# Token scales spread through memory instead of by TensorE, first scalings later, last stores from two queues

### What does this kernel compute?

```python
def act_quant(x):
    scale = 127.0 / jnp.clip(jnp.max(jnp.abs(x), axis=-1, keepdims=True), 1e-05, None)
    return jnp.clip(jnp.round(x * scale), -128.0, 127.0) / scale

# x (64, 128, 512), cond (64, 128), norm_w (512, 128), up_w (4096, 512), down_w (512, 2048), all float32
scale = cond @ norm_w.T + 1.0
ms = jnp.mean(x * x, axis=-1, keepdims=True)
h = x * (scale[:, None, :] * jax.lax.rsqrt(ms + EPS))
u = h @ up_w.T
val, gate = jnp.split(u, 2, axis=-1)
h = val * jax.nn.gelu(gate, approximate=False)
hq = act_quant(h)                     # one scale for each token
wq = weight_quant(down_w)             # -1, 0 or 1 times one scale
return hq @ wq.T + x
```

### What was edited?

The scales of groups 2 to 14 are stored to a scratch in memory (`store_scales`, one DMA of 512 separate floats) and loaded back with a broadcast to 128 partitions (`load_scales`); the four transposes remain for groups 0, 1 and 15. In SyncE's order the store stands ahead of `turn_sums`, the load behind it. `quant_scale` of those groups reads the SBUF tile `tok_scale` and not the PSUM bank; the scaling and rounding of hidden unit 0 move from the end of the group before into unit 0, behind `value2`. The last group's final matmuls go token tile by token tile over the last four hidden blocks, and its stores are split between SyncE and ScalarE.

```diff
@@ -70,6 +70,7 @@
     upw_c = up_w.rearrange("(h c j p) d -> h c p j d", h=2, j=2, p=P)
     downw_t = down_w.rearrange("(t p) f -> t p f", p=P)
     ws_dram = nc.dram_tensor("ws_scratch", [NU, P, STREAM * BLK], F16).ap()
+    stok_dram = nc.dram_tensor("stok_scratch", [2, NT], F32).ap()
     scale_dram = nc.dram_tensor("scale_scratch", [NBATCH, D], F32).ap()
 
     with ExitStack() as ctx:
@@ -108,6 +109,7 @@
         msq = sb("msq", [P, 4], F32)
         rstd = sb("rstd", [P, 4], F32)
         rms_consts = sb("rms_consts", [P, 3, 4], F32)
+        tok_scale = sb("tok_scale", [P, NT], F32)
         smax = sb("smax", [P, 1], F32)
         sone = sb("sone", [P, 2], F32)
         spow = sb("spow", [P, 1], F32)
@@ -261,6 +263,8 @@
         stok_ready = sem("stok_ready")
         ctok_ready = sem("ctok_ready")
         sbc_ready = sem("sbc_ready")
+        stok_stored = sem("stok_stored")
+        tok_scale_loaded = sem("tok_scale_loaded")
         hscaled = sem("hscaled")
         q_ready = sem("q_ready")
         hround = sem("hround")
@@ -358,6 +362,14 @@
 
             return stage16[:, (i * NU + k) * TH:(i * NU + k + 1) * TH]
 
+        def store_last(engine, i):
+
+            half, p = i // 2, i % 2
+            engine.wait_ge(y_ready, TG + i + 1)
+            for b in range(2):
+                engine.dma_start(out_v[(G - 1) * TG + 2 * p + b, half],
+                                 xres[b * HT:(b + 1) * HT, p, half, :]).then_inc(stored, 16)
+
         def batch_scale(first_batch):
             s = scaleT[:, :, bass.ds(first_batch, 2)]
             return s.unsqueeze(3).to_broadcast([P, KD, 2, HT])
@@ -418,13 +430,24 @@
                 sp.wait_ge(wlo_ready, 7 * (c + 1))
                 sp.dma_start(ws_dram[c], wslot(c % 2)).then_inc(ws_stored[c % 2], 16)
 
+            def store_scales(g):
+
+                sp.wait_ge(stok_ready, g + 1)
+                sp.dma_start(stok_dram[g % 2].rearrange("(i p) -> p i", p=P), stok[:, :],
+                             allow_slow_non_contiguous=True).then_inc(stok_stored, 16)
+
+            def load_scales(g):
+
+                sp.wait_ge(stok_stored, 16 * (g - 1))
+                sp.wait_ge(hscaled, NU * g)
+                sp.dma_start(tok_scale[:, :], stok_dram[g % 2:g % 2 + 1, :].to_broadcast([P, NT])).then_inc(
+                    tok_scale_loaded, 16)
+
             def store_group(g):
-                for i in (0, 1, 2, 3) if g in (0, G - 1) else (2, 3, 0, 1):
+                for i in (0, 1, 2, 3) if g == 0 else (2, 3, 0, 1):
                     half, p = i // 2, i % 2
                     if g == 0:
                         sp.wait_ge(y_ready, i + 1)
-                    elif g == G - 1:
-                        sp.wait_ge(y_ready, TG + i + 1)
                     else:
                         sp.wait_ge(d_read, 7 * g - half)
                     for b in range(2):
@@ -522,19 +545,24 @@
             for g in range(2, G - 2):
                 units(g, (g + 1) % 2, True)
                 load_weights((g + 1) * NU, 0)
+                store_scales(g)
                 turn_sums(g + 1, 1, (g + 1) % 2)
+                load_scales(g)
                 load_x(g + 2, 0)
                 store_group(g - 1)
             units(G - 2, 1, True)
             load_weights((G - 1) * NU, 0)
+            store_scales(G - 2)
             turn_sums(G - 1, 1, 1)
+            load_scales(G - 2)
             store_group(G - 3)
             units(G - 1, 0, False)
             store_group(G - 2)
             sp.wait_ge(stored, 128 * (G - 1))
             load_residual(G - 1, 0)
             load_residual(G - 1, 1)
-            store_group(G - 1)
+            store_last(sp, 0)
+            store_last(sp, 2)
             sp.wait_ge(stored, 128 * G)
 
         @block.gpsimd
@@ -1028,6 +1056,8 @@
 
             for u in range(1, NU, 2):
                 round_odd(u)
+            store_last(act, 1)
+            store_last(act, 3)
 
         @block.vector
         def _(dve):
@@ -1109,10 +1139,19 @@
                 dve.tensor_tensor(runmax2[:, :, 0, :], runmax2[:, :, 0, :], runmax2[:, :, 1, :],
                                   ALU.max).then_inc(max_ready, 1)
 
+            def loaded_scales(g):
+
+                return not isinstance(g, int) or 1 < g < G - 1
+
             def quant_scale(g, u):
-                dve.wait_ge(sbc_ready, g + 1)
+                if loaded_scales(g):
+                    dve.wait_ge(tok_scale_loaded, 16 * g - 16)
+                    by = tok_scale[:, :]
+                else:
+                    dve.wait_ge(sbc_ready, min(g, 2) + 1)
+                    by = stat_ps
                 dve.tensor_tensor(two(h_pair(u)), two(h_pair(u)),
-                                  stat_ps.unsqueeze(1).to_broadcast([P, 2, NT]), ALU.mult).then_inc(hscaled, 1)
+                                  by.unsqueeze(1).to_broadcast([P, 2, NT]), ALU.mult).then_inc(hscaled, 1)
 
             def quant_round(g, u, dst):
                 if u == 0 and dst is q and (not isinstance(g, int) or g > 0):
@@ -1133,6 +1172,8 @@
                 dve.wait_ge(mtok_ready, g + 1)
                 dve.reciprocal(minv[:, :], mtok[:, :]).then_inc(minv_ready, 1)
                 dve.wait_ge(minv_ready, g + 1)
+                if not isinstance(g, int) or g > 2:
+                    dve.wait_ge(stok_stored, 16 * g - 32)
                 dve.tensor_scalar(stok[:, :], minv[:, :], QMAX, None, ALU.mult).then_inc(stok_ready, 1)
 
             def output_scales(g):
@@ -1380,8 +1421,8 @@
                 token_scales(g)
                 add_product(g - 1, 5, f_down, 1, 1, after=4)
                 add_product(g - 1, 6, g_down, 1, 0, after=3)
-                quant_scale(g, 0)
                 if not more:
+                    quant_scale(g, 0)
                     quant_round(g, 0, q_last)
                     quant_scale(g, 1)
                 add_product(g - 1, 7, f_down, 0, 1)
@@ -1389,28 +1430,40 @@
 
             def group(g, more):
 
+                late = loaded_scales(g - 1)
                 for u in range(NU):
                     n = g * NU + u
                     if u > 0:
                         glu1(n - 1, u - 1)
-                    quant_round(g - 1, u, q)
+                    if u > 0 or not late:
+                        quant_round(g - 1, u, q)
                     if u > 0:
                         max_step(g, u - 1)
                     value1(n, u)
                     if more:
                         tile_of_unit(g, u)
                     gate2(n, u)
-                    if u < NU - 1:
-                        quant_scale(g - 1, u + 1)
-                    value2(n, u)
+                    if u > 0 or not late:
+                        if u < NU - 1:
+                            quant_scale(g - 1, u + 1)
+                        value2(n, u)
+                    else:
+                        value2(n, u)
+                        quant_scale(g - 1, 0)
+                        quant_round(g - 1, 0, q)
+                        quant_scale(g - 1, 1)
                     glu2(n, u)
 
             between(1)
-            with dve.Fori(0, 6) as r:
-                group(2 * r + 2, True)
-                finish(2 * r + 2)
+            group(2, True)
+            finish(2)
+            with dve.Fori(0, 5) as r:
                 group(2 * r + 3, True)
                 finish(2 * r + 3)
+                group(2 * r + 4, True)
+                finish(2 * r + 4)
+            group(G - 3, True)
+            finish(G - 3)
             group(G - 2, True)
             finish(G - 2)
             group(G - 1, False)
@@ -1626,7 +1679,8 @@
                 down_product(f_down, lambda k: q_sum(k, 0), tern_t1, False)
                 pe.wait_ge(d_read, before + 4)
                 down_product(g_down, lambda k: q_block(k, 1, 1), tern_t4, False)
-                spread_scales(g + 1)
+                if g == G - 2:
+                    spread_scales(g + 1)
                 pe.wait_ge(d_read, before + 5)
                 down_product(f_down, lambda k: q_sum(k, 2), lambda k: tern_block(k, 1, 1), False)
 
@@ -1702,14 +1756,16 @@
             pe.wait_ge(gelu1_ready, G * NU)
             pe.wait_ge(val2_ready, G * NU)
             pe.wait_ge(val1_ready, G * NU)
-            for u in range(NU - 1):
+            for u in range(NU - 2):
                 last_quantised(u)
                 for k in (2 * u, 2 * u + 1):
                     for i in range(TG):
                         last_mm(k, i)
-            last_quantised(NU - 1)
+            last_quantised(NU - 2)
             for i in range(TG):
-                for k in (NF - 2, NF - 1):
+                for k in range(NF - 4, NF):
+                    if i == 0 and k == NF - 2:
+                        last_quantised(NU - 1)
                     last = last_mm(k, i)
                 last.then_inc(down_ready, 1)
 
```

### What did one profiled run look like?

The page is one execution under the profiler, slowest core; times in us unless marked ns, Lnnn a source line. Parts: engine busy times, 40 slices in busy tenths (PEclk is TensorE's granted clock), DMA queues, the critical chain, the costliest instruction groups (busy, mean ns, idle before and its releaser), DMA issues.

```text
span 1464.5 us, 32906 instructions
## 1 busy us (share of the span) xinstructions
PE 1428.6 (98%) x12868; PEld 1263.0 (86%) x12868; DVE 1090.2 (74%) x1491; ACT 705.4 (48%) x1156; POOL 735.5 (50%) x876
## 2 busy tenths in 40 slices
PE   6988999999999999999999999999999999999997
PEld 5877878888888888888888888888888888888885
DVE  7787776777867677786767778677777777777666
ACT  6786653535345353544535354453535535354442
POOL 5674227755455354554545446364545635455340
PEclk9999999999999999999999999999999999999999
DMA  5659796665665766566667556766666476656533
GB/s 152 253 196 261 207 248 173 191 191 176 186 189 176 211 193 158 184 188 198 189 185 203 164 184 190 199 190 168 199 181 194 146 212 191 177 174 188 165 109 87
DMA packets 175575, 271.75 MB, mean 186 GB/s; under 512 B 125249, under 2 KB 125825, under 8 KB 158401
## 3 DMA queue, kind: packets, MB, share of 16 engines
q1 hardware_dynamic: 175344, 269.65, 62.6%
q10 hardware_dynamic: 80, 0.03, 0.0%
HBM read 212.63 MB, written 27.39 MB: 164 GB/s over the span
## 4 chain that ended last, share of the span: by engine, by line
PE 82%; DVE 5%; issue 4%; DMA 2%; POOL 1%; ACT 1%; SPq 1%; DVEq 0%; POOLq 0%; ACTq 0%
PE banks L1454 68%; PE banks L1604 12%; PE banks L1428 1%; PE banks L1593 1%; DMA xin<-in_x_dram 1%; DVE wwin L1053 1%; DMA wwin<-ws_scratch 1%; DVE runmax L1105 1%; DVE h L1114 1%; DVE h L1094 0%; DMA hT<-tern 0%; DVE wres L1053 0%; DVE tb L1079 0%; POOL xs L610 0%; DVE xin L1062 0%
## 5 line engine op out<-in xcount | busy, mean ns | idle before, releaser
L1454 PE MATMUL banks<-hT,wwin 128*128 128x256 f16 x7680 | 865.6, 273 | 14.4 <-ACT tb L786 5.0
L1454 PEld LDWEIGHTS banks<-hT,wwin 128*128 128x128 f16 x7680 | 748.6, 98 | 107.3 <-DVE wwin L1053 4.2
L1454 PE MATMUL banks<-hT,wres 128*128 128x256 f16 x3072 | 357.4, 273 | 0.0
L1454 PEld LDWEIGHTS banks<-hT,wres 128*128 128x128 f16 x3072 | 300.5, 98 | 34.9
L675 POOL TENSOR_TENSOR stage<-q 128x256 f16<-128x256 f16 x112 | 87.1, 778 | 380.7 <-DVE q L1124 380.7
L1074 DVE TENSOR_TENSOR tcd<-banks,tcd 128x512 f32<-128x512 f32 x128 | 88.0, 688 | 176.4 <-PE banks L1454 176.3
L1105 DVE TENSOR_TENSOR runmax<-tcd,runmax 128x1024 f32<-128x1024 f32 x105 | 143.3, 1365 | 65.5 <-ACT tcd L813 63.6
L822 ACT ACTIVATE tcd<-tcd,unscale 128x512 f32<-128x512 f32 x128 | 92.3, 721 | 142.2 <-DVE tcd L1074 142.2
L780 ACT COPY ta<-banks 128x512 f32<-128x512 f32 x128 | 75.0, 586 | 177.5 <-PE banks L1454 177.3
L1114 DVE TENSOR_TENSOR h<-h,banks 128x1024 f32<-128x1024 f32 x128 | 154.6, 1209 | 0.0
L830 ACT ACTIVATE tcd<-banks,unscale 128x512 f32<-128x512 f32 x128 | 87.9, 687 | 124.4 <-PE banks L1454 124.1
(11 more groups left out here) (164 smaller groups left out, 1417.0 us busy)
## 6 DMA issues: line engine op xcount, KB each, us to landing
wwin<-ws_scratch SPq DMA_DIRECT2D x120, 1280.0 KB, 5.9
xres<-in_x_dram SPq DMA_DIRECT2D x70, 256.0 KB, 6.7
out_dram<-xres SPq DMA_DIRECT2D x128, 128.0 KB, 2.5
xin<-in_x_dram SPq DMA_DIRECT2D x58, 256.0 KB, 4.4
ws_scratch<-wwin SPq DMA_DIRECT2D x8, 1280.0 KB, 7.3
stage<-in_L_cond_up_w_dram SPq DMA_DIRECT2D x16, 512.0 KB, 4.8
sc<-scale_scratch SPq DMA_DIRECT2D x60, 128.0 KB, 5.0
q<-in_L_cond_down_w_dram SPq DMA_DIRECT2D x2, 1024.0 KB, 7.6
```

Of the source, the lines that this page charges most:

```text
L1454: last = pe.matmul(ps[:, jj * TH:(jj + 1) * TH], wtile(u, w, w_part, jj, k), hT[:, par, a, a_part, k, :], start=fresh and first, stop=jj = ...
```

### How long did it take before?

| what | value |
|---|---|
| median of three runs | 1467.32 us |
| the profiled execution, its own time | 1466.33 us |
| span of its records | 1464.5 us |
| granted TensorE clock | 0.999 of full speed |
| TensorE matmul busy | 98% of the span |
| VectorE busy | 74% |
| GpSimd busy | 50% |
| ScalarE busy | 48% |
| moved by DMA | 271.75 MB, 186 GB/s |
| chain that ended last, share of TensorE | 82% |

### Faster or slower?

The edit cost 9.4% of the run time.

The change made the kernel slower. The median went to 1604.51 us (1602.25 to 1608.54, four runs) from 1468.62 us in the same comparison; the ratio is 1.0942, interval 1.092 to 1.0963. The profiled execution has a span of 1600.4 us, 135.9 us more than before, and a mean granted TensorE clock of 0.967.

A forecast was written before the change was run, and what follows sets the result against it. TensorE, 98% busy in the steady stretch, was taken as the bound. Dropped spread 6.0 us plus ending 2.3 us, together 8.3 us, gave 1459.0 us; 2 us of waits made it 1461.0 us, range 1457.0 to 1473.0 us.

The forecast's parts named there:

- The store makes SyncE issue the transposing DMA later, and the wait is 0 to 0.5 us in a group.: Before unit 0's third product: the store's issue, 1 to 1.5 us, uses up the slack; TensorE waits 2 us in all.
- In the strongest way to the other side the floats hold the transpose up by 2 us more, a wait of 1.5 us, about 1478 us.: Slow case: scattered floats delay the transpose 2 us more, TensorE waits 1.5 us in each of 13 groups, about 1478 us.
- VectorE has the room for the later scalings.: In unit 0: scalings moved later onto VectorE cost nothing unless they make TensorE wait; no time was added for them.
- The scales are loaded back 6 to 8 us after they are ready, in time for unit 0.: Stored after 570.2, loaded back some 6 to 8 us later, first wanted behind unit 0's second value addition, near 582.
- Dropping the spread gives 6.0 us.: Four weight loads and transposes between the sixth and seventh down products leave TensorE: 13 groups x 0.46 = 6.0 us.
- The ending gives 2.3 us.: Kernel's end: two store queues and earlier adds let the last issue end near 1460.1, not 1462.4: about 2.3 us.

### Why was the prediction wrong?

The prediction was 1461.0 us, 1457.0 to 1473.0; the changed kernel took 1604.51 us.

**The main cause** is the store of 512 single floats in each of 13 groups. Beside it the transposing DMA that brings unit 0's operands landed after 10.2 to 11.5 us and not after 4.3 us, TensorE waited 72.6 us for it in 13 waits, and ran at 0.50 of its full clock in the first 2 us behind each. Stored as 128 pieces of 16 bytes, the same 2 KB let the change run in 1498.93 us: 105.6 of the 135.9 us that were lost hang on the form of the pieces. (In that form the scales come back in another order of tokens, so it measures the cost and is no repair as it stands.) With TensorE's spread and the early scalings restored and only the store kept, the kernel took 1554.54 us with single floats and 1465.69 us with 16-byte pieces, against 1467.89 us before. Why single floats hold the other transfers up stays open: fewer pieces, larger pieces and their order in memory were changed together.

**The second cause** is the later place of unit 0's scaling and rounding on VectorE: with it and the new ending alone, the kernel lost 28.0 us.

- *The store makes SyncE issue the transposing DMA later, and the wait is 0 to 0.5 us in a group.* The danger was seen in the right place, but the term was mis-sized and put down to the wrong thing; this is the step that failed. The issue of the store took 0.37 us and not 1 to 1.5 us. The cost was in the movement: landing rose by 6 us or so, and the wait was 5.6 us in a group (72.6 over 13). With 16-byte pieces at the same place in SyncE's order, and nothing else of the change but the ending, TensorE did not wait for the transposing DMA at all. Issued by ScalarE on its own queue, begun 0.84 us behind the transposing DMA, the single floats still cost 66.3 us of waits. So SyncE's order was not the mechanism.
- *In the strongest way to the other side the floats hold the transpose up by 2 us more, a wait of 1.5 us, about 1478 us.* That was what came, with a wait about four times as long. It also left out that a waiting TensorE loses its clock: the third product of unit 0 ran at 0.50 of full speed after the gap, and the streamed matmuls' busy time rose by 38.0 us over the run (865.6 to 903.6 us), together with the smaller gaps.
- *VectorE has the room for the later scalings.* This step failed by itself. VectorE is 74% busy on average, but in unit 0 the scalings stand ahead of its gated products, those ahead of ScalarE's magnitude and squares, and these ahead of ScalarE's copy of a product sum out of PSUM (to `tb`), which TensorE needs in unit 1. With only the later scalings and the new ending the kernel took 1495.89 us, with 28.9 us of such waits where there were 1.7 us. A share of busy time over the span said nothing on the order within one unit.
- *The scales are loaded back 6 to 8 us after they are ready, in time for unit 0.* In one group of the changed kernel the load could be issued only 9.96 us after the store and took 6.7 us more (median), some 16.7 us in all. It did not show as a wait of its own there, as TensorE was already late: the scaling began at 622.85, 19.6 us after the store's issue. In the kernel before, the second value addition of unit 0, behind which they are now wanted, ended 13 us after the scales were ready (583.17 and 570.19), so by this estimate a TensorE that didn't wait would have found them late. This too hangs on the single floats: with 16-byte pieces, in one group of the whole change, the load was issued 2.4 us after the scales were ready, and the loads took 4.7 us (median): about 7 us together, as forecast.
- *Dropping the spread gives 6.0 us.* On TensorE's own account it nearly did: its busy time was 1431.4 us in the whole change with 16-byte pieces and 1436.6 us with the spread kept and only the later scalings, 5.2 us more. The time did not follow clearly (1498.93 and 1495.89 us), and what took the gain was not isolated.
- *The ending gives 2.3 us.* It gave 1.8 us, counted from the first scaling of the last group's end to the end of the span (24.84 us before, 23.01 us after).

### What carries over to other kernels?

Look at the pieces of a small transfer and not only at its bytes: here 2 KB as 512 single floats delayed a neighbour by 6 us, and giving it another queue did not help, while 128 pieces of 16 bytes did no harm that shows. Before work is moved to a later place on an engine with idle time, follow what waits behind it in that very unit, through the orders of the other engines, to the engine that sets the time. Where TensorE is the bound, price a wait with the slower matmuls that follow it.

### What did the runs show of the hardware?

- A store of 512 pieces of 4 bytes from SBUF to memory, next to a transposing DMA, took 9.1 us (median, in the changed kernel) to land, and 11.4 us from ScalarE's queue; one of 128 pieces of 16 bytes took 1.9 us (1.4 us in the whole change). Its issue cost nearly the same (0.37 and 0.32 us). The store of single floats was not timed without a transposing DMA next to it.
- A transfer whose issue began 0.84 us later, on another queue, while the other was still being issued, delayed that other one: its landing went from 4.3 to over 10 us.
- GpSimd's busy time rose from 735.5 to 816.1 us in the whole change, where VectorE reads the scales from SBUF rather than PSUM, and it was the same 816.1 us with 16-byte pieces, without the waits for the transposing DMA; with the later scalings alone, read from PSUM, it was 749.2 us. The mean of its first sum of the quantised values (`stage` from `q`) went from 778 to 933 ns. That the two engines hinder each other in SBUF is argued from this, not shown by a run of its own.
